# Cross attention: the softmax sums reach their heads' rows by two transfers instead of a matrix product

**Trace summary.** The page is one execution under the profiler, slowest core; times in us unless marked ns, Lnnn a source line. Parts: engine busy times, 40 slices in busy tenths (PEclk is TensorE's granted clock), DMA queues, the critical chain, the costliest instruction groups (busy, mean ns, idle before and its releaser), DMA issues.

```text
span 561.2 us, 16983 instructions
## 1 busy us (share of the span) xinstructions
PE 510.6 (91%) x6481; PEld 427.9 (76%) x6481; DVE 395.4 (70%) x808; ACT 322.5 (57%) x500; POOL 286.9 (51%) x213
## 2 busy tenths in 40 slices
PE   2699998799999999999999999999999885999991
PEld 1456665377888888888888888888888783999991
DVE  4867577876777877877778788788787783434552
ACT  2457665437657657566576676675766562036760
POOL 4485415584674573664755736637552016523331
PEclk9879999979999999999999999999999998799997
DMA  6007203767854836737539357376374337411103
GB/s 252 1 2 271 80 3 71 165 148 173 208 111 113 186 105 148 156 91 192 118 102 211 90 138 164 96 179 132 88 167 97 72 115 278 160 48 50 49 24 122
DMA packets 27616, 69.77 MB, mean 124 GB/s; under 512 B 11676, under 2 KB 16012, under 8 KB 27492
## 3 DMA queue, kind: packets, MB, share of 16 engines
q1 hardware_dynamic: 26248, 66.00, 46.7%
q0 software_dynamic: 1184, 2.44, 1.2%
q10 hardware_dynamic: 144, 0.77, 0.4%
HBM read 27.88 MB, written 7.82 MB: 64 GB/s over the span
## 4 chain that ended last, share of the span: by engine, by line
PE 68%; DVE 6%; ACT 3%; issue 2%; POOL 2%; DMA 2%; ACTq 0%; SPq 0%; POOLq 0%
PE PS L1816 16%; PE PS L1840 14%; PE PS L1856 14%; PE PS L2003 7%; PE PS L255 5%; DVE chunk_max L1492 4%; PE PS L2017 3%; PE PS L1869 2%; ACT k_full L269 2%; PE PS L1870 2%; PE PS L1871 2%; POOL slots L1323 2%; PE PS L1877 1%; PE PS L1865 1%; DMA both_parts<-parts 1%
## 5 line engine op out<-in xcount | busy, mean ns | idle before, releaser
L1492 DVE TENSOR_REDUCE chunk_max<-PS 128x1 f32<-128x500 f32 x336 | 212.5, 673 | 56.6 <-PE PS L1816 56.6
L1382 ACT ACTIVATE P<-PS 125x896 f32<-125x896 f32 x192 | 171.4, 914 | 125.4 <-PE PS L1840 123.0
L1816 PE MATMUL PS<-k_hi,q_block_hi 128*128 128x500 f32 x336 | 130.6, 438 | 4.7 <-DVE chunk_max L1492 2.6
L278 POOL TENSOR_TENSOR k_lo<-k_full,k_hi 128x500 fp32r<-128x500 f32 x48 | 60.6, 1264 | 133.3 <-ACT k_full L269 133.3
L1840 PE MATMUL PS<-q_stack,k_stack 97*125 97x224 f32 x768 | 120.8, 281 | 1.4 <-ACT P L1382 1.2
L1840 PEld LDWEIGHTS PS<-q_stack,k_stack 97*125 97x125 f32 x768 | 108.8, 190 | 15.0 <-ACT P L1382 5.4
L1856 PE MATMUL PS<-P,values 125*32 125x112 f32 x3072 | 83.8, 261 | 0.8 <-issue 0.7
L1856 PEld LDWEIGHTS PS<-P,values 125*32 125x32 f32 x3072 | 72.0, 110 | 15.3 <-issue 9.8
L1816 PEld LDWEIGHTS PS<-k_hi,q_block_hi 128*128 128x128 f32 x336 | 61.8, 194 | 24.6 <-DVE chunk_max L1492 12.4
L255 PE MATMUL PS<-mats,ctxT 128*125 128x128 f32 x384 | 50.0, 274 | 0.0
L1285 POOL TENSOR_TENSOR ctx_lo<-ctxT,ctx_hi 128x1500 fp32r<-128x1500 f32 x14 | 47.7, 3406 | 1.1
(11 more groups left out here) (205 smaller groups left out, 708.4 us busy)
## 6 DMA issues: line engine op xcount, KB each, us to landing
k_stack<-k_hi SPq DMA_DIRECT2D x128, 187.5 KB, 4.6
k_stack<-k_lo SPq DMA_DIRECT2D x64, 187.5 KB, 4.4
ctxT<-ctx_in SPq DMA_DIRECT2D x15, 750.0 KB, 4.2
slots<-slots_in SPq DMA_DIRECT2D x1, 4615.0 KB
experts<-wgu_in SPq DMA_DIRECT2D x8, 512.0 KB, 6.2
experts<-wd_in SPq DMA_DIRECT2D x8, 256.0 KB, 8.1
tokens<-slots SPq DMA_DIRECT2D x21, 65.0 KB, 1.8
both_parts<-parts SPq DMA_DIRECT2D x4, 256.0 KB, 3.4
```

Source lines behind the costliest of these rows:

```text
L278: nc.gpsimd.tensor_tensor(k_lo[:, j, k], k_full[:, k], k_hi[:, j, k].bitcast(F32), ALU.subtract).then_inc(k_lo_ready, 1)
L1382: nc.scalar.activation(P[:, t % RING, :].rearrange("p (a n) -> p a n", a=2), PS[0:KR, 2 * (t % 2):2 * (t % 2) + 2, 0:HALF], ACT.Exp).then_ ...
L1492: nc.vector.tensor_reduce(out=chunk_max[:, n // KC, n % KC:n % KC + 1], in_=PS[:, max_bank(b, n), 0:KW], axis=AX.X, op=ALU.max).then_inc(m ...
L1816: nc.tensor.matmul(PS[:, max_bank(b, n), 0:KW], q_block_hi[:, j, 128 * t:128 * t + 128], k_hi[:, j, KW * c:KW * c + KW], start=True, stop= ...
```

**Starting point.**

- median of 3 runs: 565.56 us (560.63 to 567.5)
- the profiled execution's own time: 563.36 us
- its span: 561.2 us
- TensorE products (PE), weight loads (PEld) busy: 510.6 us (91%), 427.9 us (76%)
- VectorE, ScalarE, GpSimd busy: 395.4 us (70%), 322.5 us (57%), 286.9 us (51%)
- 144.5 to 446 us: PE, VectorE, ScalarE busy: 297.41, 237.60, 196.04 of 301.50 us
- 144.5 to 446 us: granted clock, share of the DMA engines: 1.00, 0.58
- reciprocal (L1514): 32 times, 845 ns mean

**Computes.**

```python
# x: (16, 56, 128), ctx_1024: (16, 1500, 128), 16 heads of DEPTH 8
q = _split_heads(query @ wq.T + bq, B)
k = _split_heads(value @ wk.T + bk, B)
v = _split_heads(value @ wv.T + bv, B)
scores = jnp.einsum('bhqd,bhkd->bhqk', q, k) / scale
attn = jax.nn.softmax(scores, axis=-1)
ctx = jnp.einsum('bhqk,bhkd->bhqd', attn, v)
ctx = ctx.transpose(0, 2, 1, 3).reshape(B, -1, D_MODEL)
return ctx @ wo.T + bo
```

**Change tried.** The spreading product stays for the last batch alone, in two halves. For the other 15, ScalarE copies OSUM with its columns put in another order, writes the four sum rows twice to DRAM (`store_sums`, slot 1), and reads them back, each to 8 rows (`spread_sums`, slot 3, after a wait for the store). In this layout a row holds only the sums of its own half of the heads, so one reciprocal of 112 columns is taken (slot 5), and the product with it is in slot 5. TensorE's wait at the head of a new batch is for the copy, no longer for the reciprocals.

```diff
...
-    den = (row[:, None] == 32 * (row[None, :] // 32) + 16) * 1.0
+    side = np.where(row[None, :] % 32 < 16, row[None, :] % 32 // 8, row[None, :] % 32 // 24)
+    own_sum = row[:, None] == 32 * (row[None, :] // 32) + 16
+    den = np.concatenate([(own_sum & (side == e)) * 1.0 for e in range(2)], axis=1)
...
+        sums = nc.dram_tensor("sums", (4, 2, 4 * N), F32, kind="Internal").ap()
...
-            SUMS_SLOT, DEN_SLOT, INVERT_SLOTS, SCALE_SLOT, OUT_SLOT = 1, 2, [3, 4], 4, 8
+            SUMS_SLOT, SPREAD_SLOT, INVERT_SLOT, SCALE_SLOT, OUT_SLOT = 1, 3, 5, 5, 8
...
-            heads_inverse = sb2("heads_inverse", [128, 4 * N])
+            sums_spread = sb2("sums_spread", [128, 2 * N])
+            heads_inverse = sb2("heads_inverse", [128, 2 * N])
...
+            sums_stored = sem("sums_stored")
+            sums_loaded = sem("sums_loaded")
...
-            DEN = PS[:, 6, 4 * N:8 * N]
+            DEN = PS[:, 6, 4 * N:6 * N]
...
-                        nc.scalar.copy(heads_sum[:, :], OSUM).then_inc(o_copied, 1)
+                        by_side = heads_sum[:, :].rearrange("p (e r n) -> p r e n", r=2, e=2)
+                        nc.scalar.copy(by_side, OSUM.rearrange("p (r e n) -> p r e n", r=2, e=2)).then_inc(o_copied, 1)
+
+                    def store_sums(b):
+                        act.wait_ge(o_copied, b + 1)
+                        nc.scalar.dma_start(sums, heads_sum[16:128:32, :].unsqueeze(1).broadcast_to([4, 2, 4 * N])
+                                            ).then_inc(sums_stored, 16)
+
+                    def spread_sums(b):
+                        act.wait_ge(sums_stored, 16 * (b + 1))
+                        by_side = sums.rearrange("k c (e n) -> (k c e) n", e=2).unsqueeze(1).broadcast_to([16, 8, 2 * N])
+                        nc.scalar.dma_start(sums_spread[:, :], by_side).then_inc(sums_loaded, 16)
...
+                            if t == SPREAD_SLOT and later(b, 1):
+                                spread_sums(b - 1)
...
+                                store_sums(b - 1)
...
-                    def invert(b, a):
-                        half = slice(2 * N * a, 2 * N * a + 2 * N)
-                        dve.wait_ge(den_done, b + 1)
-                        nc.vector.reciprocal(heads_inverse[:, half], DEN[:, half]).then_inc(den_inverted, 1)
+                    def invert(b):
+                        last = isinstance(b, int) and b == B - 1
+                        dve.wait_ge(*(den_done, 1) if last else (sums_loaded, 16 * (b + 1)))
+                        nc.vector.reciprocal(heads_inverse[:, :], DEN if last else sums_spread[:, :]).then_inc(den_inverted, 1)
...
-                        dve.wait_ge(den_inverted, 2 * b + 2)
+                        dve.wait_ge(den_inverted, b + 1)
...
-                        by_part = [t[:, :].rearrange("p (a n) -> p a n", n=N) for t in (heads_inverse, heads_sum)]
-                        nc.vector.tensor_tensor(heads_out2[:, :, j, 0:N], *by_part, ALU.mult).then_inc(o_scaled, 1)
+                        both_sides = [128, 2, 2, N]
+                        nc.vector.tensor_tensor(heads_out2[:, :, j, 0:N].rearrange("p (r e) n -> p r e n", e=2),
+                                                heads_sum[:, :].rearrange("p (e r n) -> p r e n", r=2, e=2),
+                                                heads_inverse[:, :].rearrange("p (r n) -> p r n", r=2).unsqueeze(2)
+                                                .broadcast_to(both_sides), ALU.mult).then_inc(o_scaled, 1)
...
-                        if t == SCALE_SLOT:
+                        if t == SCALE_SLOT - 1:
...
-                                if t in INVERT_SLOTS:
-                                    invert(b - 1, INVERT_SLOTS.index(t))
+                                if t == INVERT_SLOT:
+                                    invert(b - 1)
...
-                    for a in range(2):
-                        invert(B - 1, a)
+                    invert(B - 1)
...
-                                pe.wait_ge(den_inverted, 2 * b)
+                                pe.wait_ge(o_copied, b)
...
-                    def denominators(b):
-
-                        pe.wait_ge(o_copied, b + 1)
-                        nc.tensor.matmul(DEN, C["den"], heads_sum[:, :], start=True, stop=True
-                                         ).then_inc(den_done, 1)
+                    def last_denominators():
+
+                        pe.wait_ge(o_copied, B)
+                        for e in range(2):
+                            last = nc.tensor.matmul(DEN, C["den"][:, 128 * e:128 * e + 128],
+                                                    heads_sum[:, 2 * N * e:2 * N * e + 2 * N], start=(e == 0), stop=(e == 1))
+                        last.then_inc(den_done, 1)
...
-                                if t == DEN_SLOT:
-                                    denominators(b - 1)
...
-                    denominators(B - 1)
+                    last_denominators()
...
```

**Effect.** The kernel now needs 5.0% more time.

The kernel after takes 591.76 us (median of 4 runs, 588.1 to 595.59) against 564.75 us for the kernel before on the same chips: a ratio of 1.050 (95% interval 1.0454 to 1.0546), 27 us slower. The profiled execution took 595.59 us, its span is 593.4 us.

A forecast was written before the change was run, and what follows sets the result against it. The prediction took TensorE to bound the cross attention, busy 297.4 of 301.5 us. From 565.6 us it took some 9 us of gain and added 4 us of key read delays: about 561 us, range 553 to 569 us.

The forecast's parts named there:

- the unlikely way: Slot 3: store lands in 4.6 us, ScalarE holds the key read 1.4 us in 15 periods; 578 us, chance 0.08.
- 3.6 us of room: ScalarE's queue, slot 3: store leaves about 299.7, key read starts at 303.3; landing was taken as 2.5 to 3 us.
- 4 us in all: Slot 3: the wait for the store delays the key read some 0.2 to 0.3 us a period, added to the time.
- the row of the key stacks: Profile row for transfers: a large key transfer lands in 4.6 us.
- mostly hidden: ScalarE's queue: two added issues in each batch; one such took 0.39 us and ran beside an activation.
- the 9 us of gain: Sum of work and waits removed from TensorE, and the reciprocal after the last batch: some 9 us together.
- The row that I leaned on: Profile row for transfers: a small transfer lands in 1.8 us.
- 6 us for the product: TensorE: spreading product removed in 15 batches, a half read as 0.22 us, both about 0.4 us; 6 us saved.
- The 2.1 us: TensorE: its wait for the reciprocal before the next sum goes, 2.1 us in total.
- VectorE's 13 us of reciprocals: VectorE: one reciprocal of 0.85 us less in each batch, 13 us, nearly all off the path.
- The 0.8 us of the reciprocal after the last batch: Tail chain: one removed VectorE reciprocal stands there, after the last batch; 0.8 us saved.
- in a pause: Slot 5: second transfer has about as long before VectorE needs it, and VectorE pauses there.

**Why the prediction was wrong: the store's landing was timed too short, and the gain was not there.**

I forecast 561 us (553 to 569), no change; it is 591.8 us, 27 us slower than the kernel before.

**The main cause is ScalarE's wait, in slot 3, for the store of the sums, placed ahead of the reading of the first key chunk.** With that wait moved to slot 8 and both transfers still issued in their places (the second reading a constant, so that it depends on nothing), the kernel took 567.7 us, 24 us less. With the whole computation kept and only the order changed, key chunk first and the wait behind it, it took 568.8 us, 23 us less. I had named this mechanism and what it would hold (key read, then the bank, then TensorE), but as the unlikely way, at 578 us, with 8% for slower by over 2%.

**The step that failed is the time of the store.** I took 2.5 to 3 us to landing, between 1.8 us for a transfer that lands in SBUF and 4.6 us for the key stacks, against 3.6 us of room between the store and the key read, and wrote a delay of 0.2 to 0.3 us a period, 4 us in all. That delay did not even follow: 3 us in 3.6 us of room leaves none. The store released ScalarE 4.11 to 5.00 us after its issue began (median 4.60, twelve periods), so the row of the key stacks, which I had kept for the unlikely way, was the right one. I also called the issues mostly hidden. One that follows a wait is not: the second issue, 0.55 us, could only start after the landing, and the key read behind it began another 0.29 us later. Together the key read came 5.35 to 6.29 us after the copy of the sums, where it was 4.00 us: 1.8 us later on average, 21 us in twelve periods, which is what I had worked out for the unlikely way. It came to 592 and not to 578 us because the 9 us of gain were not there, and because of the clock (below). A period went from 22.13 to 24.31 us.

The row that I leaned on, 1.8 us, was of loads on another queue; none of the rows was of a small write to DRAM with the key stacks under way. The packets show where the time went. In the one period in which I followed them (4.17 us to the release), the key stacks kept the DMA engines busy, and the first packet of the store moved 2.8 us after the issue; all twelve had passed by 3.4 us, and the release came 0.8 us behind them. In the last period that has a store, with no key stack issued, the second issue came 2.62 us after the store's: there my 2.5 to 3 us would have done. That the packets stood behind those of the key stacks is the plain reading, but no run has the store without them. The Trainium skill says in "DMA: Bandwidth & Descriptors" (Anatomy of one DMA, there of transfers that GpSimd issues) that a semaphore wait is served by the issuing sequencer before the transfer is sent off, and that completion can take surprisingly long when the target is HBM. The trace agrees with the first: ScalarE ran nothing from the end of its exponentials at 318.04 to the issue at 319.19. Of the second it shows 0.8 us behind the last packet, the smaller part of the 4.17 us.

**The gain of 9 us was not there.** Without either transfer and without the spreading product the kernel took 563.2 us, and the one before 562.8 us beside it (ratio 1.0002, 0.9978 to 1.0025). With both transfers issued and nobody waiting for them it was 562.2 against 564.1 us (0.9969, 0.9942 to 0.9996), so a gain of 0 to 3 us. I had 6 us for the product, "all on the bounding engine". The size was right: from the start of the value projection ahead of it to the scores behind it TensorE took 1.70 us with the product (299.73 to 301.43) and 1.33 us without (298.25 to 299.58), though not by my reading, as the row at 300.60 holds both halves and not one. But TensorE, busy 297 of 301.5 us, is not bound by itself at every point: behind the spreading product, the first product of the key projection waits for a bank that VectorE must empty after it has read the values. From that reading to the key product it is 1.33 us with the spreading product and 1.33 us without; the wait grew from 0.19 to 0.40 us. The sign was in the kernel before, as a short wait for the maxima ahead of that key product, 2.4 us in 13 spells of about 0.19 us. The 2.1 us that I had counted for TensorE's wait for the reciprocals, six spells, did not come back either: without them there are 36 spells of "issue" (time in which the weight loads of `weigh` wait for nothing that the profile shows), 11.3 us, where there were 30, 9.8 us. That VectorE's 13 us of reciprocals would be off the path was right. The 0.8 us of the reciprocal after the last batch did come back: from the last copy of the sums to the scaling it is 2.0 us and was 2.7 us.

**The second transfer** I had put at nothing, as VectorE would come to it in a pause. In the kernel after VectorE waits only 2.4 us for it, but that is because TensorE is later anyway. When the main wait is gone it shows: 5.5 us between the kernel in which VectorE waits for it (567.7 us) and the same without that wait (562.2 us), 5.9 us by their ratios to the kernel before.

**Ruled out:** that the issues and the traffic of the transfers cost the time (both issued, nobody waiting: 562.2 us); that VectorE, held in slot 5 by the later reciprocal, was the main cause (with that reciprocal left in slot 5 and only ScalarE's order changed it is 568.8 us; moved to slot 7 with the order unchanged, 607.1 us, slower still).

**The granted clock** adds a part that I had not thought of. It was 1.00 in all periods before; in the kernel after it fell to 0.93 in four of the twelve that wait for the store, which took some 1.9 us more than the other eight, and to 0.92 and 0.89 in the last two. What made it fall is not shown. At equal clock over the whole execution, 0.963, the kernel after still took 588.1 us, 25 us more than the kernel before in its profile.

**What to carry to other kernels.**

A transfer that depends on another one puts a wait into the queue that issues it, and everything behind it in that queue waits as well: time the first transfer by one with the same traffic around it, and put the second issue behind whatever another engine needs, not at the first place where the data might be there. Before counting work taken from a 99% busy engine as gain, look at the next instruction there that waits for another engine, however shortly: if that engine's chain starts before the removed work, the time may not be saved. A microsecond of room against a latency that is only guessed is no room.

**What the runs showed of the hardware.**

- The 7 KB store to DRAM on ScalarE's queue released its waiter 4.11 to 5.00 us after its issue began while key stacks were under way, and in at most 2.62 us where none was issued. The 56 KB transfer back had a median of 3.5 us (2.5 to 5.0). The same pattern read from the constants in place of the stored sums took 5.4 us (2.9 to 5.8). It was also issued earlier, 2.1 us behind the store and not 4.2; which of the two makes the difference is not shown.
- An issue took 0.53 to 0.59 us on ScalarE's queue here, where the one in the kernel before took 0.39 us; in the kernel with both transfers issued and nobody waiting they cost nothing that can be seen (562.2 us, where it was 563.2 us without transfers).
- VectorE's scaling, two inputs from SBUF, takes 0.39 us, but 1.07 and 1.11 us where it fell beside GpSimd's product into `k_lo` (1.27 us from 307.07 beside the 1.07 us from 307.51 with the order alone changed; 1.26 us from 310.53 beside the 1.11 us from 310.93 with the wait for the store moved to slot 8). The Trainium skill, "GPSIMD Engine Reference", Specifications, says that GpSimd shares its SBUF interfaces with VectorE and that instructions with two SBUF inputs contend; the traces agree.
